# Second layer's cross attentions: the sums leave PSUM through ScalarE, the values through VectorE, with a semaphore each

## The edit

At each change of group, DVE copies bank 6 alone (`values_lifted`). ACT copies bank 7 (`sums_lifted`) after the exponentials of the new group's first step, once the last `add_up` of the old group is done and, from the second change on, once the group before has been divided. PE waits for the values before the first `weigh` of the new group and for the sums before its first `add_up`. DVE waits for both before the first reciprocal.

```diff
-                   "dc", "pads_zero", "split", "scored", "exped", "masked", "weighed", "lifted", "divided") as (
+                   "dc", "pads_zero", "split", "scored", "exped", "masked", "weighed", "values_lifted", "sums_lifted", "divided") as (
...
 # PE, weigh(n)
                     if first_ and g:
-                        pe.wait_ge(lifted, 2 * g)
+                        pe.wait_ge(values_lifted, g)
...
 # PE, add_up(n)
                     g, kt = steps[n]
+                    if kt == order[0] and g:
+                        pe.wait_ge(sums_lifted, g)
...
 # ACT, after the two exponentials of step n
+                    if kt == order[0] and g:
+                        act.wait_ge(weighed, n)
+                        if g >= 2:
+                            act.wait_ge(divided, g - 1)
+                        act.copy(rs[:, :], psum[:, 7, :]).then_inc(sums_lifted, 1)
...
 # DVE
                         if s == 0:
-                            dve.wait_ge(lifted, 2 * g)
+                            dve.wait_ge(values_lifted, g)
+                            dve.wait_ge(sums_lifted, g)
                         then(dve.reciprocal(rs[:, part], rs[:, part]))
...
                         if g:
                             dve.wait_ge(divided, g)
-                        dve.tensor_copy(ob[:, :], psum[:, 6, :]).then_inc(lifted, 1)
-                        dve.tensor_copy(rs[:, :], psum[:, 7, :]).then_inc(lifted, 1)
+                        dve.tensor_copy(ob[:, :], psum[:, 6, :]).then_inc(values_lifted, 1)
```

More of the change, by code:

```diff
@@ L683, in whole_heads @@
         with stage(nc, tag, "projected", "taken", "split_by_pool", "stored", "placed_a", "placed_b", "measured", "freed",
-                   "dc", "pads_zero", "split", "scored", "exped", "masked", "weighed", "lifted", "divided") as (
+                   "dc", "pads_zero", "split", "scored", "exped", "masked", "weighed", "values_lifted", "sums_lifted", "divided") as (
                 block, projected, taken, split_by_pool, stored, placed_a, placed_b, measured, freed,
-                dc, pads_zero, split, scored, exped, masked, weighed, lifted, divided):
+                dc, pads_zero, split, scored, exped, masked, weighed, values_lifted, sums_lifted, divided):
             placed = (placed_a, placed_b)
```

## What the kernel has to compute

```python
def _mha(x, y, wq, wk, wv, ..., causal):          # H = 16 heads, D = 32
    xn, yn = _ln(x, ...), _ln(y, ...)
    q = jnp.einsum('bsc,hcd->bhsd', xn, wq)
    k = jnp.einsum('btc,hcd->bhtd', yn, wk)
    v = jnp.einsum('btc,hcd->bhtd', yn, wv)
    a = jax.nn.softmax(jnp.einsum('bhsd,bhtd->bhst', q, k) * D ** (-0.5), axis=-1)
    if causal:
        a = a * mask                              # after the softmax
    o = jnp.einsum('bhst,bhtd->bhsd', a, v)
    ...
x = _ln(xx, ln1_g, ln1_b)
x = x + _mha(x, x, a1_..., causal=True)           # stage "e1", 512 keys
x = _ln(x, ln2_g, ln2_b)
return x + _mha(x, ee, a2_..., causal=False)      # stage "e2", 1024 keys
```

## The kernel as it stood

| | |
|---|---|
| median of three runs | 4267.11 us (4262.97 to 4271.28) |
| profiled execution, its own time | 4261.89 us |
| its span in the profile | 4260.2 us |
| PE busy | 3427.1 us (80%) |
| DVE busy | 2217.2 us (52%) |
| ACT busy | 1646.0 us (39%) |
| POOL busy | 925.8 us (22%) |

### Its profile

One profiled execution on the slowest core, in us unless ns is written; L12 is line 12 of the kernel. 1 busy time (PEld: TensorE's weight loads), 2 busy tenths in 40 slices (PEclk: granted clock), 3 DMA queues, 4 the chain that ended last, 5 costly groups with the idle time before them and its releaser, 6 DMA issues. The chain is left out here.

```text
span 4260.2 us, 56640 instructions
## 1 busy us (share of the span) xinstructions
PE 3427.1 (80%) x21582; PEld 1879.1 (44%) x21582; DVE 2217.2 (52%) x4246; ACT 1646.0 (39%) x2459; POOL 925.8 (22%) x1011
## 2 busy tenths in 40 slices
PE   3887678898897688898886688988877788965997
PEld 2423453426324445245334435254234534254886
DVE  3464766553564855644557764634647665530111
ACT  1343653243342743333345632433436532411221
POOL 0200642101201732011104612012005421032111
PEclk9989789999898699999898799999897899977999
DMA  4111102201202011111102012011111022034554
GB/s 81 38 56 60 15 12 71 63 17 38 68 12 74 1 43 55 49 34 44 52 25 55 1 43 84 20 41 38 56 60 15 6 77 58 15 121 140 173 173 164
DMA packets 242482, 239.79 MB, mean 56 GB/s; under 512 B 111726, under 2 KB 209244, under 8 KB 239900
## 3 DMA queue, kind: packets, MB, share of 16 engines
q1 hardware_dynamic: 231344, 214.02, 17.1%
q10 hardware_dynamic: 7116, 11.77, 0.8%
q0 software_dynamic: 3744, 10.26, 0.6%
HBM read 167.24 MB, written 68.76 MB: 55 GB/s over the span
## 5 line engine op out<-in xcount | busy, mean ns | idle before, releaser
L857 ACT ACTIVATE prob<-psum 128x1024 f32<-128x1024 f32 x384 | 372.2, 1021 | 549.7 <-PE psum L777 549.7
L1190 ACT ACTIVATE prob<-psum 128x1024 f32<-128x1024 f32 (+3 forms) x384 | 331.5, 914 | 424.9 <-PE psum L1110 424.9
L898 DVE TENSOR_REDUCE scr<-psum 128x1 f32<-128x512 f32 x576 | 369.0, 685 | 197.5 <-PE psum L764 193.9
L1229 DVE TENSOR_REDUCE stats<-psum 128x1 f32<-128x512 f32 (+3 forms) x576 | 334.0, 620 | 162.0 <-PE psum L1098 156.8
L1110 PE MATMUL psum<-stack 32*128 32x512 f32 (+3 forms) x1536 | 212.1, 623 | 48.8 <-ACT prob L1190 40.9
L774 PE MATMUL psum<-stack 32*128 32x512 f32 x1536 | 226.6, 660 | 15.1 <-ACT prob L857 9.7
L395 PE MATMUL psum<-ident 128*128 128x128 f32 x1736 | 212.7, 281 | 14.6 <-PEq L1816 9.6
L395 PEld LDWEIGHTS psum<-ident 128*128 128x128 f32 x1736 | 206.8, 197 | 24.4 <-issue 23.6
L805 PE MATMUL psum<-prob,ones_f 128*32 128x512 f32 x1536 | 202.9, 596 | 0.0
L1125 PE MATMUL psum<-prob,vbig 128*32 128x512 f32 (+3 forms) x1536 | 193.7, 577 | 4.3 <-ACT prob L1190 4.3
L2796 DVE TENSOR_SCALAR yg<-psum,xg 128x256 f32<-128x256 f32 x46 | 22.3, 484 | 307.1 <-PE psum L2750 307.1
(11 more groups left out here) (449 smaller groups left out, 6681.0 us busy)
## 6 DMA issues: line engine op xcount, KB each, us to landing
ew<-in_L_ffn_W SPq DMA_DIRECT2D x46, 1024.0 KB, 7.6
stack<-q_terms SPq DMA_DIRECT2D x144, 128.0 KB, 2.4
w_mlp<-in_L_xattn_a_li_w SPq DMA_DIRECT2D x16, 1024.0 KB, 7.2
q_terms<-parts SPq DMA_DIRECT2D x96, 128.0 KB, 2.1
stack<-k_terms SPq DMA_DIRECT2D x72, 128.0 KB, 2.8
w_mlp<-k_terms SPq DMA_DIRECT2D x36, 256.0 KB, 4.5
w_mlp<-a_terms SPq DMA_DIRECT2D x36, 256.0 KB, 5.1
a_keys<-stack SPq DMA_DIRECT2D x4, 2048.0 KB, 6.3
```

The lines of the kernel that those rows point to most:

```text
L857: act.activation(prob[:, i % 4, :, :], psum[:, 2 * p:2 * p + 2, :], ACT.Exp, scale=scale).then_inc(exped, 1)
L898: dve.tensor_reduce(found[:, c:c + 1], ring(i), AX.X, ALU.max).then_inc(freed, 1)
L1190: act.activation(prob[:, i % 4, :, q0:T], psum[:, 2 * p:2 * p + 2, q0:T], ACT.Exp, scale=scale).then_inc(exped, 1)
L1229: dve.tensor_reduce(found[:, c:c + 1], ring(i)[:, 0:keys_of(t)], AX.X, ALU.max).then_inc(freed, 1)
```

## Expected

PE was taken to bound both attentions, alternating with DVE and ACT. Idles of 7.6 and 2.4 us made 10.0 us, plus 1 us for the clock, giving 4256 us, range 4247 to 4265.

## Measured

The kernel needs nearly the same time, 0.3% less.

| | before | after |
|---|---|---|
| median, 17 runs each | 4263.59 us | 4252.91 us |
| range of the runs | 4256.73 to 4274.95 | 4240.73 to 4263.72 |
| ratio | | 0.997, 95% interval 0.996 to 0.998 |
| span of the profiled execution | 4260.2 us | 4251.2 us |

What follows compares the result with a forecast made beforehand.

Steps and rivals of the forecast that it cites:

- PE waits for the second copy: At changes of group in "e1" and "e2", PE idles until DVE's second copy ends, 0.63 us at 12 places.
- The prediction's sum: Idle removed at changes of group: 12 times, 7.6 us, plus 4 times at the second of "e1", 2.4 us: 10.0 us.
- the copy's leaving DVE that pays: At changes of group, taking the second copy off DVE puts the values out by about 857.10; the 0.63 us go.
- ACT's copy hides: At changes of group ACT is mostly idle and its copy half as wide as a 0.97 us exponential, so it should hide.
- The danger named: Second change of "e1": ACT's copy delays exponentials; PE waiting, other gains swallowed, loses 4 times 1.9 us, 4275 us; slower 0.04.
- Nothing at the third change: At the third change of group PE has no such idle, so nothing is won.
- The clock at the late change: Second change of "e1": shorter idle may keep PE's clock, up to 1 or 2 us each time; 1 us taken in all.

Runs made afterwards that it cites:

- e1: Not a run: the kernel's stage with 512 keys, once in each of four batches; at equal clock 73.6 us before the change, 72.4 us after.
- e2: Not a run: the kernel's stage with 1024 keys, once in each of four batches; at equal clock 143.0 us before the change, 141.8 us after.

## Review

### Why the prediction was right, and where it was off

**PE waits for the second copy: right, and this is the main cause.** The stage with 512 keys is "e1", the one with 1024 keys "e2", and each runs once in each of four batches. Before, DVE made both copies of a finished head group and PE's first weighing of the next group waited for both. At the first change of group in "e1" and the first two in "e2" PE stood 0.63 us for it, and 0.03 us after the change; at the second of "e1" 2.25 us became 1.65. That is 16 x 0.60 = 9.6 us of the 10.7 us measured (4263.59 to 4252.91 us). The prediction's sum for the same places was 10.0 us, as it let the 0.63 us go whole where 0.03 stayed. At equal clock the stages are shorter by just these idles: "e1" went from 73.6 to 72.4 us and "e2" from 143.0 to 141.8. With a third copy that PE also had to wait for, these idles grew by 0.6 us again and the kernel took 4281.18 us. With four more small matmuls behind "e1", in the kernel before and in the changed one alike, the distance was 9.5 us; with eight it was 6.3 us, within the scatter of the runs.

**That it is the copy's leaving DVE that pays: not so.** The prediction had the 0.63 us go because the change takes the copy off DVE, so that the values would be out by 857.10. They were out by then in the kernel before too (856.42 + 0.68 us); PE just could not be told of it before the second copy had ended. With both copies kept on DVE, values first, and only the semaphore split in two, one for each copy, the kernel took 4249.23 us, ratio 0.9968 (0.9957 to 0.9978), with the same idles of 0.03 and 1.65 us. The second copy then runs under the weighing, which takes 1.06 us. ACT's part in the change is not needed for the gain.

**ACT's copy hides: right.** It takes 0.59 us. The danger named, that at the second change of "e1", where DVE is late, the exponentials start some 1.9 us later, came about (they began 1.31 us before the values' copy, and 0.47 us after it in the changed kernel), and PE did not wait for them: "e1" is 72.4 us with the sums' copy on ACT and 72.4 with both on DVE.

**Nothing at the third change: right.** The prediction had PE wait for no copy there. It has no idle there before or after, in either stage.

**The clock at the late change: right in kind, the size not settled.** The prediction allowed 1 us in all, reading a lower clock from a weighing of 1.53 us against 0.87 in the first batch. In the profiled execution of before, two of four "e1" had a stretch near the lower clock behind the 2.25 us of idle (0.55 over 696.30 to 699.60) and took 75.1 instead of 73.6 us. After, none had. Between the two profiled executions that is 3.0 us, three times the term. Taking all profiled "e1" together, 6 of 12 had it at an idle of 2.25 us in the kernel before, with and without the added matmuls, and 0 of 16 at 1.65 us in the kernel after, with and without them, and in the kernel with only the semaphore split. The medians leave 1.1 us beyond the idles (10.7 less 9.6), with an interval of 8.5 to 17 us for the whole, too wide to tell 1 from 3; the mean granted clock over all runs is 0.906 after and 0.905 to 0.906 before.

**What the sum left out, and where luck helped.** It took all other stretches as fixed. Between the two profiled executions the stretch before the first "e1" moved by +9.6 us, those from "e1" to "e2" by -3.5 and those to the next "e1" by -4.3, none of them edited. In the first of these PE's same matmuls took 11.2 us more, at a clock of 0.87 instead of 0.89. In "e2" one batch of the kernel after was 143.5 instead of 141.7 us. In these two executions such differences roughly cancelled, which nothing in the prediction assured. That the time of 4252.91 us lies 3 us under the forecast of 4256 is because the median of before itself was 3.5 us lower over 17 runs than over the first three; the gain itself, 11 forecast and 10.7 measured, came out closer than runs that scatter by 18 us before and 23 us after let one expect.

**What stays open.** A short idle was not enough for a shorter time. With the sums' copy on ACT, but PE made to wait for both copies before it weighs, the idles were short as well (0.14 and 1.76 us in "e1", none in "e2"), and at equal clock the stages were as short as in the changed kernel to 0.2 us; yet the kernel took 4267.41 us, and 4267.13 us with four more small matmuls behind "e1". With both copies on DVE, a semaphore for each, and a wait for both at the second change of "e1" alone it took 4273.79 us, 24.6 above the kernel without that one wait. Four idles of 0.6 us count 2.4 us of that. Most of the rest is the clock: in the profiled executions the same matmuls took 14.6 us of the 18.0 us more, and the mean granted clock over 8 runs each was 0.897 with that wait and 0.907 without. For the joint wait with the copy on ACT it was 0.902 over 12 runs, against 0.906 in the changed kernel. Why the clock falls in 5 of 8 "e1" after 1.76 us and in none of 16 after 1.65, and why unedited stretches run lower in these kernels, no run here separates.

### What to carry to other kernels

A consumer that reads two results at different times should have a semaphore for each: the first matmul group may start on the first copy, and the second copy hides under it, on whichever engine. Count the gain at each place from the timeline, by how long the consumer idles and when the first of the results was there; here 16 of 24 places paid. For a change worth 0.3%, compare it on more than one schedule, and read the granted clock of every run beside its time: the same change gave 10.7, 9.5 and 6.3 us on three schedules here, and one added wait came with a clock lower by 0.010 and a loss ten times its counted idle.

### What the runs showed of the hardware

The granted clock of TensorE does not follow from the length of the idle before it alone. Profiled "e1" stretches with a low part: 0 of 16 after an idle of 1.65 us, 5 of 8 after 1.76 (sums' copy on ACT, PE waiting for both copies), 6 of 12 after 2.25 in the kernel before, 1 of 4 after 2.24 (a wait for both copies at this change alone), 1 of 4 after 2.84 (a third copy to wait for). Each cost 1.5 to 1.7 us. Windows of "e1" of the kernel with 1.76 us, one with and one without, show the price:

```profile
656.30:730.60 74.30, 63.35 (x605) 21.16 (x605) 49.67 (x87) 32.46 (x35) 13.02 (x32) 0.98 0.11 22
2507.60:2580.20 72.60, 61.65 (x605) 20.74 (x605) 49.67 (x87) 32.46 (x35) 13.02 (x32) 1.00 0.11 23
```

The same instruction stream in four batches of one execution got different clocks: before, 75.1, 73.6, 75.1 and 73.6 us. The Trainium skill ("TensorE: Matmul & The Clock Gate", Part 1: The HAM clock gate) says that the monitor behind the clock runs freely and is not reset when a kernel starts, so that the moment of a transition depends on where in it the first matmul lands. The traces agree in that equal batches got different clocks; no run here shows the monitor itself.

Two kernels that differ by one wait worth 2.4 us of counted idle (both copies on DVE with a semaphore for each, and the same with a wait for both at the second change of "e1") differed by 24.6 us in their medians of 8 runs, 4249.23 to 4273.79 us, and their runs do not overlap (up to 4255.62, and from 4264.28). The mean granted clock over these runs was 0.907 and 0.897. Such a difference is not the noise of single runs; what in the schedule makes it is open.
